# Attention of layers 0, 1 and 3: sixteen units of four heads by 256 queries instead of eight of four heads by 512

### Which function is being tuned?

```python
scores = einsum('bhid,bhjd->bhij', q, k) * scale      # 16 heads x 1024 queries x 6404 keys
scores = masked(scores, mask)
attn = softmax(scores, axis=-1)                       # the row's maximum is taken off first
out = einsum('bhij,bhjd->bhid', attn, v).reshape(b, sq, 128)
return out @ Wout + bout
```

### Which lines change?

Units become four heads by QU = 256 queries: 16 of them for a layer, of 51 **steps** each. A step is what half a tile was: two slots, two exponentials, half the sums, one fill. The slots hold other things. A slot was one head by 512 queries, in one matmul; now it is two heads (one of each pair) by 256 queries each, in two matmuls of 256 columns, so that a step has four score matmuls instead of two. The fills are the same (52 for a unit, 832 for a layer). One `turn` fills one slot (512 columns and 4 x 128) and is copied in one cast; it waits only until one slot is free. The order of a step is `scores(step+1)`, [heads], `sums(step-1)`, one fill; in the first step of a unit the last sums stand before the scores. The lead is 10 fills as before; the turn stands at step 45 of 51, the heads at step 3. DVE keeps the reduction and the negation of the maxima, on half as many elements; the four small instructions that split them go to GpSimd, each waiting for the one before. The queries of unit 1 are loaded before the keys of the second pair. The exponentials have four buffers of half the size instead of three.

```diff
-    UNITS = NG * NQC
-    QT = QC // P
-    ITEMS = G * QT
+    QU = 256
+    NQU = N // QU
+    UNITS = NG * NQU
+    STEPS = UNITS * KT
+    QT = QU // P
+    ITEMS = 2 * QT
-    LEAD = 20
-    TURN_AT = 48
-    HEADS_AT = 2
-    PROBS = 3
+    LEAD = 10
+    TURN_AT = 45
+    HEADS_AT = 3
+    PROBS = 4
...
+        def step_fills(step):
+            done = lambda n: min(UNITS * FILLS, FILLS + LEAD + n * FILLS // KT)
+            return range(0, done(0)) if step < 0 else range(done(step), done(step + 1))
+        def slot_use(step, j):
+            u, k = step // KT, step % KT
+            return 2 * step + j + 1 + u + (1 if k > TURN_AT and u + 1 < UNITS else 0)
...
             load_queries(0)
+            load_queries(1)
             load_keys(0, range(2, G))
             sp.dma_start(v_all[:, :, :, :], vst_l).then_inc(v_loaded, 16)
-            load_queries(1)
...
+            def scores(step):
+                u, k = step // KT, step % KT
+                use = slot_use(step, 0)
+                if k == 0:
+                    pe.wait_ge(slot_out, turn_use(u) + 1)
                 if use >= 2:
                     pe.wait_ge(slot_out, use - 1)
                 for pair in range(2):
+                    for half in range(2):
+                        rows = slice(64 * half, 64 * half + ROWS)
+                        last = pe.matmul(score[(use + half) % 3][:, pair * QU:(pair + 1) * QU],
+                                         kg[u // NQU % 2][rows, pair, k * P:(k + 1) * P], qb[u % 2][rows, pair, :],
+                                         start=True, stop=True)
+                        if pair == 1:
+                            last.then_inc(scored, 1)
...
+            def turn(u):
+                use = turn_use(u)
+                pe.wait_ge(placed, u + 1)
+                if use >= 3:
+                    pe.wait_ge(slot_out, use - 2)
...
+            for step in range(STEPS):
+                u, k = step // KT, step % KT
                 if k == TURN_AT and u + 1 < UNITS:
                     turn(u + 1)
+                if k == 0 and step:
+                    sums(step - 1)
+                if step + 1 < STEPS:
+                    scores(step + 1)
                 if k == HEADS_AT and u:
                     heads(u - 1)
+                if k:
+                    sums(step - 1)
+                row_fills(step, step_fills(step))
...
+        @block.gpsimd
+        def _(pool):
+            shift = [place[:, :, :, AUX + 2 * i + 1] for i in range(3)]
+            flat = lambda t: t[:, :].rearrange("p (t s) -> p t s", s=2)
+            pool.wait_ge(cleared, 5)
+            for u in range(UNITS):
+                pool.wait_ge(lowered, u + 1)
+                if u:
+                    pool.wait_ge(scored, turn_use(u - 1) + 1)
+                pool.tensor_copy(shift[0], flat(neg)).then_inc(split, 1)
+                pool.wait_ge(split, 3 * u + 1)
+                pool.tensor_tensor(flat(rest), flat(neg), shift[0], ALU.subtract).then_inc(split, 1)
+                pool.wait_ge(split, 3 * u + 2)
+                pool.tensor_copy(shift[1], flat(rest)).then_inc(split, 1)
+                pool.wait_ge(split, 3 * u + 3)
+                pool.tensor_tensor(shift[2], flat(rest), shift[1], ALU.subtract).then_inc(placed, 1)
...
-                    if (n + 2) % FILLS == 0:
-                        place_tops(u, use + 1)
+                    if (n + 1) % FILLS == 0:
+                        dve.wait_ge(reduced, use + 1)
+                        if u:
+                            dve.wait_ge(placed, u)
+                        dve.tensor_reduce(neg[:, :], partial[:, u % 2, :, :], AX, ALU.max, negate=True).then_inc(lowered, 1)
```

More of the change, by code:

```diff
@@ L929, in scores @@
                     pe.wait_ge(slot_out, use - 1)
[L930 to L938, removed]
+                for pair in range(2):
+                    for half in range(2):
[5 more added lines that the diff above has]
+                            last.then_inc(scored, 1)
@@ L939, in sums @@
+            def sums(step):
+                u, k = step // KT, step % KT
+                if step == 0:
                     pe.wait_ge(v_loaded, 16)
-                if k == 0 and u and part == 0:
+                if k == 0 and u:
                     pe.wait_ge(ob_ready, u)
-                if part == 0:
-                    pe.wait_ge(slot_out, slot_use(tile, G - 1) + 1)
+                pe.wait_ge(slot_out, slot_use(step, 1) + 1)
                 for j in range(G):
-                    last = pe.matmul(acc[32 * j:32 * j + VW, columns], v_all[:, k, u // NQC * G + j, :],
-                                     prob[tile % PROBS][:, j // 2, j % 2, columns], start=(k == 0 and part == 0),
-                                     stop=(k == KT - 1 and part == 1), skip_group_check=True)
@@ L948, in sums @@
-                if part == 1:
-                    last.then_inc(summed, 1)
+                    last = pe.matmul(acc[32 * j:32 * j + VW, :], v_all[:, k, u // NQU * G + j, :],
+                                     prob[step % PROBS][:, j % 2, j // 2 * QU:(j // 2 + 1) * QU],
+                                     start=(k == 0), stop=(k == KT - 1), skip_group_check=True)
+                last.then_inc(summed, 1)
             def turn(u):
@@ L1002, in _, with exponentials @@
         def _(act):
-            def exponentials(tile):
-                for j in range(G):
-                    use = slot_use(tile, j)
+            def exponentials(step):
+                for j in range(2):
+                    use = slot_use(step, j)
                     act.wait_ge(scored, use + 1)
[L1008 to L1011, removed]
+                    if step >= PROBS:
+                        act.wait_ge(summed, step - PROBS + 1)
+                    act.activation(prob[step % PROBS][:, j, :], score[use % 3][:, :], ACT.Exp).then_inc(slot_out, 1)
             def keep_queries(u):
@@ L1024, in keep_sums @@
                     act.wait_ge(att_ready, u)
-                act.copy(ob[:, :], acc[:, :]).then_inc(ob_ready, 1)
+                act.copy(ob[:, :], acc).then_inc(ob_ready, 1)
             act.wait_ge(acc_zeroed, 1)
             keep_queries(0)
-            for tile in range(UNITS * KT):
-                u, k = tile // KT, tile % KT
-                exponentials(tile)
+            for step in range(STEPS):
+                u, k = step // KT, step % KT
+                exponentials(step)
                 if k == TURN_AT and u + 1 < UNITS:
@@ L1082, in _ @@
             search(-1)
-            for tile in range(UNITS * KT):
-                u, k = tile // KT, tile % KT
+            for step in range(STEPS):
+                u, k = step // KT, step % KT
                 if k == HEADS_AT and u:
-                    heads(u - 1, bank_use(row_pairs(tile).start, tile) - 1)
-                search(tile)
-            heads(UNITS - 1, UNITS * FILLS // 2 + UNITS - 1)
+                    heads(u - 1, bank_use(step_fills(step).start, step) - 1)
+                search(step)
+            heads(UNITS - 1, UNITS * FILLS + UNITS - 1)
 def project(nc, att, wo, bo, gate, xs, ident, tag):
```

151 lines of the change are left out of this document (55 added, 96 removed).

### What did one profiled run look like?

How to read it: one execution, slowest core, us unless ns; L and a number is a source line. 1 busy time by engine, 2 the same in 40 slices (tenths; PEclk the granted TensorE clock), 3 DMA queues, 4 the chain that set the end, 5 groups by cost and what they waited for, 6 DMA issues and landing times. The chain is left out here.

```text
span 7953.9 us, 124573 instructions
## 1 busy us (share of the span) xinstructions
PE 5961.1 (75%) x45261; PEld 1971.2 (25%) x45261; DVE 6492.8 (82%) x11562; ACT 5294.9 (67%) x8777; POOL 718.6 (9%) x394
## 2 busy tenths in 40 slices
PE   5799997599997455534554777768888886899987
PEld 2122222122222111101110111125555542222223
DVE  5999972799993799999997999976556666999934
ACT  3399995099997455534545999965556651799992
POOL 2000000000000000000000000044445540000000
PEclk8699998699999555555556999989889996899998
DMA  7100001300000000000002000000000002000001
GB/s 224 39 18 3 18 2 48 74 4 18 17 3 5 22 9 9 9 8 8 9 4 50 17 7 13 2 30 9 15 15 12 9 9 59 4 17 18 3 2 48
DMA packets 112350, 176.41 MB, mean 22 GB/s; under 512 B 14817, under 2 KB 94725, under 8 KB 106750
## 3 DMA queue, kind: packets, MB, share of 16 engines
q1 hardware_dynamic: 111774, 168.91, 8.2%
HBM read 125.66 MB, written 43.21 MB: 21 GB/s over the span
## 5 line engine op out<-in xcount | busy, mean ns | idle before, releaser
L1045 DVE TENSOR_REDUCE a_partial<-a_row 128x2 f32<-128x988 f32 x2496 | 2740.3, 1175 | 82.6 <-PE a_row L919 79.2
L1010 ACT ACTIVATE a_prob<-a_score 128x512 f32<-128x512 f32 x4896 | 2648.9, 594 | 115.1 <-PE a_score L932 102.2
L945 PE MATMUL a_acc<-a_prob,a_v_all 128*9 128x256 f32 x19584 | 1527.8, 384 | 0.6 <-ACT a_prob L1010 0.6
L522 ACT COPY m_rows<-m_score 128x1536 f32<-128x1536 f32 (+1 forms) x640 | 760.8, 1250 | 847.1 <-DVE m_edge L573 692.2
L581 DVE MAX8 m_cand<-m_rows 128x8 f32<-128x192 f32 x4352 | 1213.9, 332 | 13.2 <-ACT m_rows L522 13.2
L501 PE MATMUL m_score<-m_kb,m_qb 54*128 54x512 bf16 (+1 forms) x1664 | 765.3, 607 | 415.5 <-ACT m_rows L522 349.4
L803 DVE SCALAR_TENSOR_TENSOR a_prob<-a_score,a_prob 128x1024 f32<-128x1024 f32 x816 | 924.8, 1209 | 38.6 <-ACT a_prob L779 38.6
L779 ACT ACTIVATE a_prob<-a_score,a_lower 128x1024 f32<-128x1024 f32 x816 | 865.9, 1111 | 85.3 <-PE a_score L720 34.8
L919 PE MATMUL a_row<-x_first_keys,a_qn 54*128 54x494 bf16 x2496 | 552.9, 440 | 194.1 <-DVE a_partial L1045 187.7
L932 PE MATMUL a_score<-a_qb,a_kg 54*128 54x512 bf16 x2448 | 469.6, 380 | 55.2 <-ACT a_prob L1010 12.2
L720 PE MATMUL a_score<-a_qb,a_kg 54*128 54x512 bf16 x1632 | 318.5, 390 | 255.5 <-DVE a_prob L803 232.4
(11 more groups left out here) (312 smaller groups left out, 6351.2 us busy)
## 6 DMA issues: line engine op xcount, KB each, us to landing
kst<-kv_parts SPq DMA_DIRECT2D x48, 384.0 KB, 3.9
vst<-kv_va SPq DMA_DIRECT2D x48, 288.0 KB, 4.2
e_cb<-comb SPq DMA_DIRECT2D x25, 512.0 KB
a_v_all<-vst SPq DMA_DIRECT2D x3, 3672.0 KB
a_kg<-kst SPq DMA_DIRECT2D x36, 306.0 KB
x_first_keys<-kst SPq DMA_DIRECT2D x24, 306.0 KB
a_kg<-kst SPq DMA_DIRECT2D x36, 204.0 KB
qst<-q_parts SPq DMA_DIRECT2D x24, 256.0 KB
```

Of the source, the lines that this page charges most:

```text
L522: act.copy(rows[i][:, c * CH:c * CH + n], score[(i * NCH + c) % 2][:, 0:n]).then_inc(copied, 1)
L945: last = pe.matmul(acc[32 * j:32 * j + VW, columns], v_all[:, k, u // NQC * G + j, :], prob[tile % PROBS][:, j // 2, j % 2, columns], star ...
L1010: act.activation(prob[tile % PROBS][:, j // 2, j % 2, :], score[use % 3][:, :], ACT.Exp).then_inc(slot_out, 1)
L1045: dve.tensor_reduce(partial[:, u % 2, 2 * item:2 * item + 2, c], row[use % 2][:, :, 0:CW], AX, ALU.max).then_inc(reduced, 1)
```

### What were the times without the change?

| what | value |
|---|---|
| median of 3 runs | 7952.15 us (7946.94 to 7953.99) |
| profiled execution: its own time / its span | 7953.99 us / 7953.9 us |
| busy, share of the span | PE 75%, DVE 82%, ACT 67%, POOL 9% |
| `attend_with_max`, first reduce to last exponential, layer 0 | 195.8 to 1265.2 us |
| the same, layers 1 and 3 | 1472.6 to 2542 us, 6678.7 to 7748 us |

### What did the forecast say?

DVE narrowly bounds the middle stretch (1.094 us a reduce; PE 1.08, ACT 1.075). Per layer -57.8 + 56.9 - 3.6 + 4.7 - 1.4 - 54.3 - 0.5 = -56 us, -168 for three: 7784 us, range 7745 to 7885.

### Did it help?

The edit saved 2.7% of the run time.

The changed kernel takes **7735.2 us** (7731.4 to 7741.0), 0.973 of the kernel before (95% interval 0.9717 to 0.9744). The kernel before is at 7949.75 us here, the median of four runs, so this is 214.6 us less, where 168 were forecast. The profiled execution spans 7739.2 us, 214.7 less than before, 71.6 for a layer.

The account below looks back on a forecast made before the run.

Parts of the forecast that it names:

- Search ahead of the turn: Stretch before a layer's first turn: 62 fills instead of 114, turn after 60 reduces instead of 112; -57.8 us a layer.
- same reduces later: Middle stretch: the 52 fills move there, where DVE is the bound; +56.9 us a layer.
- split: DVE in the middle stretch: 15 breaks of 0.37 us replace 7 of 1.31; -3.6 us a layer.
- heads: DVE in the middle stretch: 14 heads of 0.64 us instead of 6 of 0.71; +4.7 us a layer.
- Idle times: DVE idle in the middle stretch: 5.8 us at the start plus 1.2 a unit, against 24.0 before; -1.4 us a layer.
- Score matmuls: PE's step: two more 256-column matmuls and weight loads cost 0.02 us, giving 1.10, still beside DVE.
- The rival of loads in series: PE's step: four weight loads of 0.105 us, nothing hidden, make it 1.29 us; 8174 us, slower; chance 0.08.
- The end: After DVE's last reduce: 60.8 steps left instead of 111.8 halves; -54.3 us a layer.
- PE as the bound: Middle stretch: at 0.10 us a handover PE's unit takes 61.6 us, 43 us a layer; 7914 us; chance 0.10.
- Dear turns: At turns: GpSimd's chain at its upper bound, 7822 us; with the lower clock after all 15 turns, 7885 us; chance 0.13.
- Late keys: Second pair's keys, needed at 224 us instead of 252, arrive late: 21 us a layer, 7847 us; chance 0.04.
- Better: Middle stretch: the 1.2 us of idle a unit vanish; 7736 us; chance 0.05.

Follow-up runs that it names:

- two edits: Kernel before with the maxima's split on GpSimd: 7911.0 us; with the turn moved behind the fill, waiting slot by slot: 7921.3 us; with both: 7903.3 us.

### Why was the prediction wrong, and where it was right?

*Search ahead of the turn, same reduces later, split, heads.* Right: -57.9 for -57.8; +56.9; the negation costs 0.30 (312.78 to 313.08) for 0.37; the heads 0.59 (327.69 to 328.28) for 0.64. Together 1.8 us a layer better than forecast.

*Idle times.* This term failed, in size. I gave a unit 1.2 us and the start 5.8. The middle stretch of 868.5 us holds 772 x 1.094 = 844.6 us of reduces, 4.5 of negations and 8.3 of heads, so 11.1 idle, 5.1 of it in the start (3.14 + 1.19 + 0.74): **0.4 us a unit, not 1.2**, 11.5 us a layer and 34 of the 47 that were missed. The three pieces of 0.4:

- At the turn 0.3 stays, near the 0.4, though not by the way that I gave. GpSimd's chain is 1.1 us, not 2.0: its instructions take 0.22 and a wait on its own last one 0.06 to 0.08 us, and not the 0.24 of the earlier trace rows. It hides in the 1.4 us that I had worked out, so PE's 0.6 us of wait is not there. What makes PE's next fill late is the turn's own work and the 0.16 us for DVE; with the chain back on DVE the 0.3 is the same.
- Behind the copy of the sums 0.1 is left of 0.5 in the kernel before. PE's wait for ACT there is 0.43 us, where it was 0.88 (the two lines below). The change halves the copy and puts the last sums ahead of the scores, and I had looked at the copy's size only; no run takes these two apart.
- The 0.4 "for the interplay" had no row behind it, and nothing of it appeared.

PE behind the copy, in the kernel before and in the changed one:

```profile
567.57 0.39 PE L932 MATMUL a_score<-a_qb,a_kg 54*128 54x512 bf16 x2 [0.88 <-ACT a_prob L1010]
```

```profile
382.41 0.39 PE L935 MATMUL a_score<-a_qb,x_first_keys 54*128 54x256 bf16 x4 [0.43 <-ACT a_prob L1008]
```

Of the idle time in the kernel before, I also took for the turn's own what was in greater part the lower clock behind it: 1.47 of 2.75 us at 15 of 18 turns, by the table above. In the changed kernel no later turn has it.

*Score matmuls.* Near: the 0.02 us a step was 0.00. The rival of loads in series is refuted, at 256 and at 128 columns. I had its price from a misread row: the 0.42 us of the earlier trace rows run from the first load's start to the last one's end, across a matmul of 512 columns; each of the four lasts 0.10 and the last three start 0.06 us apart, so they overlap. The loads of the changed kernel:

```profile
L935 PEld LDWEIGHTS a_score<-a_qb,x_first_keys 54*128 54x128 bf16 x4896 | 148.7, 94 | 168.0 <-ACT a_prob L1008 34.4 <-issue 10.6 <-ACT a_qb L1015 3.0
```

For these 128 columns the rule of the Trainium skill on a load's length ("TensorE: Matmul & The Clock Gate", "LDWEIGHTS (loading the stationary operand)") gives 107 ns; this trace has 94, and the measurement decides. With either length this trace and the rule go together only if loads are off PE's path, as they are here: the four loads of 94 ns add up to 0.38 us, and the step has 0.31 us from scores to sums; with eight, 0.75 us stand against 0.32.

*The end.* -56.4 for -54.3. The 51 steps fewer at ACT's rate were right. Behind the last reduce ACT has 115 exponentials now and had 217 before (I counted 121.6 and 223.6; ACT was three steps further at both), 102 fewer at 0.538 us: 54.9. Its last group before was

```profile
1161.93 103.26 ACT L1010 ACTIVATE a_prob<-a_score 128x512 f32<-128x512 f32 x192 [0.37 <-PE a_score L932]
```

against 92 now. The turn, the copy and the waits beside them went from 3.2 to 1.7 us. My 1.073 us, 120.0 / 111.8, held these at full size, and I added 0.5 for them on top instead of taking some off. 2 us a layer.

*Rivals.* PE as the bound: refuted by the split on DVE, which cost its full length. Dear turns: no; the price of 1.5 us for a turn followed by the lower clock was about right (1.47), but the clock never fell. Late keys: PE has no wait for them, and the first 52 reduces run without a gap. "Better" (7736 us, the idle time of the units gone) has the measured time, in part by luck: a third of that idle time is still there, and 12 of the 47 us came from the other terms. I gave it 0.05, as I had no row of a turn with one slot.

What stays open: why the clock stays up at one turn of six in the kernel before, though PE's waits there are the same to 0.01 us.

### What carries over to other kernels?

Where one stream of work prepares units for another, the second waits for the first unit and works alone on the last. Halving the unit halves that, as long as the busiest engine's whole work stays the same, and here this was worth 167 of 215 us. A short wait costs its own length only as long as the clock stays up: compare the same place wherever it repeats, with the granted clock beside it, before you give idle time to a cause. And where two edits keep the same thing from happening, its price is won once: 39.5 and 29 us made 47. Take an instruction's wait from rows of the same kind of wait; the one row that I had was three to four times too long.

### What was not expected of the hardware?

A dependent chain on GpSimd: starts of 128x8 instructions, each waiting for the last by a semaphore, lie 0.27 to 0.30 us apart, 0.20 to 0.24 of it busy. In two row groups, weight loads of 128 columns hide behind 128-column matmuls as well: a step with eight of them took 1.09 us, with two of 512 columns 1.08. In the kernel before, a drop of the granted clock behind a turn, one or two of PE's fills long, cost DVE 1.47 us.

The lead of 6 fills gave the best kernel of the study, 7720.5 us; taking four of them from ahead of the first turn changed nothing that could be told.
